# Three more load slots in pass 2, in memory that held h's low parts in pass 1

**Profile.** One profiled execution on the slowest core, in us unless ns is written; L12 is line 12 of the kernel. 1 busy time (PEld: TensorE's weight loads), 2 busy tenths in 40 slices (PEclk: granted clock), 3 DMA queues, 4 the chain that ended last, 5 costly groups with the idle time before them and its releaser, 6 DMA issues.

```text
span 443.8 us, 7543 instructions; the slowest of 8 cores (440.7 to 443.8 us)
## 1 busy us (share of the span) xinstructions
PE 426.2 (96%) x1914; PEld 331.6 (75%) x1914; DVE 367.8 (83%) x518; ACT 361.3 (81%) x455; POOL 0.8 (0%) x8
## 2 busy tenths in 40 slices
PE   1999999999999999999999999999999999999997
PEld 1545557778888878888877877878778687887896
DVE  1546647898899988999879999999899889899652
ACT  2565657799999979999998898988889889699532
POOL 0000000000000000000000000000000000000000
PEclk9999999999999999999999999999999999999999
DMA  7999999999999999999999989999999999994000
GB/s 202 323 319 339 303 345 326 346 302 344 320 341 317 339 317 338 315 337 335 302 285 292 276 260 299 319 351 325 338 319 339 320 332 313 315 315 181 2 0 25
DMA packets 36185, 128.84 MB, mean 290 GB/s; under 512 B 4272, under 2 KB 4784, under 8 KB 36144
## 3 DMA queue, kind: packets, MB, share of 16 engines
q1 hardware_dynamic: 36144, 128.35, 89.5%
HBM read 128.07 MB, written 0.26 MB: 289 GB/s over the span
## 4 chain that ended last, share of the span: by engine, by line
PE 79%; DMA 10%; DVE 5%; ACT 3%; issue 3%; DVEq 0%; SPq 0%; ACTq 0%
PE ps L907 20%; PE ps L901 19%; PE ps L902 19%; PE ps L894 9%; PE ps L860 6%; DMA raw<-adj_nat 6%; PE ps L922 3%; DMA raw<-adj_t 3%; PE ps L821 2%; PE ps L951 1%; DMA x<-x_in 1%; ACT hi L669 1%; DVE lo_slot L807 1%; DVE own L795 1%; ACT own L584 1%
## 5 line engine op out<-in xcount | busy, mean ns | idle before, releaser
L669 ACT ACTIVATE hi<-raw 128x1024 fp32r<-128x1024 f32 x212 | 217.6, 1051 | 37.9 <-DMA raw<-adj_nat 18.8
L901 PE MATMUL ps<-hi,s_hi 128*128 128x512 f32 x240 | 99.0, 413 | 0.0
L902 PE MATMUL ps<-hi,s_lo 128*128 128x512 f32 x240 | 93.8, 391 | 0.0
L807 DVE TENSOR_TENSOR lo_slot<-raw,hi 128x1024 fp32r<-128x1024 f32 x72 | 87.8, 1220 | 5.5 <-ACT hi L669 4.0
L901 PE MATMUL ps<-hi,node_hi 128*128 128x512 f32 x214 | 88.8, 415 | 0.0
L902 PE MATMUL ps<-hi,node_lo 128*128 128x512 f32 x214 | 83.5, 390 | 0.0
L902 PEld LDWEIGHTS ps<-hi,s_lo 128*128 128x128 f32 x240 | 45.2, 188 | 10.2 <-issue 1.7
L901 PEld LDWEIGHTS ps<-hi,s_hi 128*128 128x128 f32 x240 | 45.1, 188 | 10.2 <-issue 1.7
L807 DVE TENSOR_TENSOR node_lo<-raw,hi 128x1024 fp32r<-128x1024 f32 x35 | 42.7, 1219 | 10.0 <-PE ps L907 7.1
L901 PEld LDWEIGHTS ps<-hi,node_hi 128*128 128x128 f32 x214 | 40.2, 188 | 11.2 <-issue 3.5
L902 PEld LDWEIGHTS ps<-hi,node_lo 128*128 128x128 f32 x214 | 40.2, 188 | 9.9 <-issue 2.4
(11 more groups left out here) (90 smaller groups left out, 555.3 us busy)
## 6 DMA issues: line engine op xcount, KB each, us to landing
raw<-adj_nat SPq DMA_DIRECT2D x128, 512.0 KB, 11.5
raw<-adj_t SPq DMA_DIRECT2D x112, 512.0 KB, 9.3
x<-x_in SPq DMA_DIRECT2D x3, 512.0 KB, 12.4
x<-x_in SPq DMA_DIRECT2D x2, 256.0 KB, 6.2
out<-x SPq DMA_DIRECT2D x2, 128.0 KB, 1.7
w_sb<-w_in SPq DMA_DIRECT2D x1, 64.0 KB, 8.8
b_sb<-b_in SPq DMA_DIRECT2D x1, 64.0 KB, 11.3
ev_sb<-evals SPq DMA_DIRECT2D x1, 16.0 KB, 11.0
```

Source lines behind the costliest of these rows:

```text
L669: nc.scalar.activation(hi_of(u), source(u), ACT.Copy).then_inc(hi_done, 1)
L807: nc.vector.tensor_tensor(lo_of(u), source(u), hi_of(u).bitcast(F32), ALU.subtract).then_inc(lo_done, 1)
L901: nc.tensor.matmul(ps[:, bank, :], still_hi[:, tile, :], moving, start=first, stop=False)
L902: nc.tensor.matmul(ps[:, bank, :], still_lo[:, tile, :], moving, start=False, stop=False)
```

**Old kernel.**

- time, median of 3: 444.39 us (442.55, 444.41, 444.39)
- the profiled execution: 445.29 us; span of its slowest core 443.8 us, of the others 440.7 to 443.5 us
- TensorE (PE) busy: 426.2 us (96%)
- VectorE (DVE) busy: 367.8 us (83%)
- ScalarE (ACT) busy: 361.3 us (81%)
- loads and stores: 128.84 MB, mean 290 GB/s
- issues of `raw` loads: pass 1: 1.5 to 211.3 us; pass 2: 213.0 to 400.3 us
- granted TensorE clock: 0.999 to 1.000 on all cores

**Reference program.**

```python
h = jnp.maximum(_layernorm(x, axis=-1), 0.0)          # x: (4096, 128), adj: (4096, 4096), f32
x_spec = jnp.einsum('nk,nc->kc', adj, h)              # pass 1
coefs = jnp.exp(-evals * t_eff)[:, None]
x = x + jnp.einsum('nk,kc->nc', adj, coefs * x_spec)  # pass 2
h = jnp.maximum(_layernorm(x, axis=-1), 0.0)
sens = jnp.exp(-(1.0 / adj - 1.0) ** 2 / (2.0 * 0.5 * 0.5))
weights = jnp.where(adj < 1.0, sens, 0.0)
x = x + weights @ (h @ W + B)                         # messages
```

**Modification.** The tensor `node_lo` (low parts of h, 16 KB a partition) is read by the last product of pass 1 and held, in pass 2, one lo slot (its last 8 tiles) and the low parts of three blocks of messages. Its first 12 KB now also carry another name, `more_raw`: three load slots of 4 KB. The messages' low parts move to blocks 3 to 5 of `node_hi`. Pass 1's loads use the ten old slots as before. In pass 2 a load of a split unit goes to whichever of 13 slots is free first, one of a whole unit to one of the ten; the first load into each new slot waits for the last unit of pass 1.

```diff
+MESSAGE_LO = 3
+MORE_RAW = 3
+def raw_slots():
+    free_at = [-1] * RAW + [H_END] * MORE_RAW
+    user = [None] * (RAW + MORE_RAW)
+    uses = [0] * (RAW + MORE_RAW)
+    slots, before, nth_use = [], [], []
+    for n, u in enumerate(LOADED):
+        fit = range(RAW if is_whole(u) or UNITS[u][0] == SPECTRUM else RAW + MORE_RAW)
+        slot = min(fit, key=lambda k: (free_at[k], k))
+        slots.append(slot)
+        before.append(user[slot])
+        uses[slot] += 1
+        nth_use.append(uses[slot])
+        free_at[slot], user[slot] = u, u
+    return slots, before, nth_use
+RAW_SLOT, RAW_BEFORE, RAW_USE = raw_slots()
...
-    node_lo = sb("node_lo", [P, TILES, C], F32R)
+    with nc.sbuf_tensor("node_lo", [P, TILES, C], F32R) as node_lo:
+        pass
+    more_raw = sb("more_raw", [P, MORE_RAW, UNIT])
+    sb("node_lo_rest", [P, TILES * C - MORE_RAW * UNIT])
...
-        return raw[:, NTH_LOADED[u] % RAW, :]
+        slot = RAW_SLOT[NTH_LOADED[u]]
+        return raw[:, slot, :] if slot < RAW else more_raw[:, slot - RAW, :]
...
-            eng.wait_ge(raw_here[NTH_LOADED[u] % RAW], 16 * (NTH_LOADED[u] // RAW + 1))
+            eng.wait_ge(raw_here[RAW_SLOT[NTH_LOADED[u]]], 16 * RAW_USE[NTH_LOADED[u]])
...
-                if n >= RAW:
-                    before = LOADED[n - RAW]
+                before = RAW_BEFORE[n]
+                if before is None and n >= RAW:
+                    sp.wait_ge(unit_used, H_END + 1)
+                elif before is not None:
                     wait_split(sp, before)
...
-                    nc.vector.tensor_tensor(block_of(node_lo, nth), messages_of(m), block_of(node_hi, nth).bitcast(F32),
+                    nc.vector.tensor_tensor(block_of(node_hi, MESSAGE_LO + nth), messages_of(m), block_of(node_hi, nth).bitcast(F32),
...
-                                multiply(half, k, node_lo[:, first + k, :], moving, 1, 3)
+                                multiply(half, k, node_hi[:, BLOCK * MESSAGE_LO + first + k, :], moving, 1, 3)
```

More of the change, by code:

```diff
@@ L314, in build_program @@
     w_here = sem("w_here")
-    raw_here = [sem(f"raw_here{i}") for i in range(RAW)]
+    raw_here = [sem(f"raw_here{i}") for i in range(RAW + MORE_RAW)]
     own_turned = sem("own_turned")
@@ L545, in _ @@
                     src = adj_t[UNITS[u][1] - 1, UNITS[u][2]]
-                sp.dma_start(raw_of(u), src).then_inc(raw_here[n % RAW], 16)
+                sp.dma_start(raw_of(u), src).then_inc(raw_here[RAW_SLOT[n]], 16)
             for half in range(HALVES):
```

**Outcome.** The kernel needs nearly the same time, 0.35% less.

Over 20 runs of each, the changed kernel takes 442.87 us (median; 441.62 to 444.31) and the kernel before 444.38 us (442.55 to 445.56). The ratio is 0.9965, with a 95% interval of 0.9954 to 0.9977: 1.5 us or 0.35% faster, within the half per cent. The range of the prediction, 440.0 to 444.8 us, holds it; the forecast gain was 2 us.

What follows compares the result with a forecast made beforehand. Pass 2 was taken as near TensorE's own pace, held up by VectorE from 240 to 270 us and by transfers after 280 us. TensorE's gaps less VectorE's hold-ups gave 444.4 less about 2 us: 442.3 us, range 440.0 to 444.8 us.

Steps and rivals of the forecast that it cites:

- The lead is gathered early and spent late: Pass 2: three slots let loads be issued while VectorE is behind, 240 to 270 us; that lead is spent after 280 us.
- ScalarE's waits for loads: Pass 2 after 280 us: ScalarE waits for a load eleven times, 5.0 us in all; most of it should go.
- The size of the lead: Up to 4.8 us at 1.6 us a unit; usable: idle transfer time 240 to 270 us, some 2 us, and a little around.
- Visible gaps of TensorE: Pass 2 after 280 us: 1.74 us of gaps, perhaps as much hidden in waiting matmuls, counts for the end.
- The term taken off for VectorE: Deducted from TensorE's gaps: what VectorE still holds up, being 8.1 to 9.0 busy in those stretches; no separate size given.
- The sum: Whole kernel: 444.4 less about 2 us, predicted as 442.3 us.
- The stretch before 280 us: Part of pass 2 limited by VectorE, full from 240 to 270 us; claimed to gain nothing.
- The way to a slower kernel: Earlier loads stretch VectorE's and ScalarE's instructions or other cores' transfers: 446 us; chance of over 0.5% slower 0.07.

**Why the prediction was right, and where its sizes were off.**

The kernel got 1.5 us faster, 444.38 to 442.87 us. The main cause: the waits for loads in pass 2, which stopped ScalarE and through it TensorE, are gone. Pass 2 took 208.9 to 211.6 us by core before and takes 208.3 to 208.6 us now; with half of pass 2's traffic left out and the ten old slots it takes 208.3 to 208.7 us, so no wait for a load is left. The slots act early: from 233 to 300 us VectorE is busy 66.6 of 67 us and gives slots back late, and with 13 slots the loads go on meanwhile. They gather a lead: data that has landed before it is needed. The gain shows from 300 to 360 us, where TensorE on core 3 is busy 60.00 us instead of 58.14.

- **The lead is gathered early and spent late: right.** With the new slots open only to loads issued up to about 283 us, pass 2 took 208.3 to 208.5 us on all cores (ratio to the kernel before 0.9940, on another chip). Open only from 295 us on, they gave nothing (ratio 0.9996, 0.9979 to 1.0013; pass 2 up to 210.3 us). With the memory laid out as in the change but the slots unused, the ratio was 0.9987 (0.9971 to 1.0003), and pass 2 had a mean of 209.4 us over the cores (209.9 before, 208.5 with the change). So 0.9 of the 1.4 us that pass 2 gained go with the use of the slots; the other 0.5 us isn't told apart from the rest of the change or from the spread between executions.
- **ScalarE's waits for loads, 5.0 us on the slowest core, mostly go: right.** In the profiled executions they fell from 28.6 us on the eight cores together to nothing.
- **The size of the lead: too small.** The prediction took the idle transfer time from 240 to 270 us, some 2 us, which fits the DMA share (0.91 and 0.92). The bytes say more. Against its own 325 GB/s, the 266 and 258 GB/s that it read lose 3.9 us in the two windows of 10 us alone (an estimate from these rates), and what was gained is of that size: the eight cores moved a mean of 300.9 GB/s from 233 to 300 us before and 322.0 GB/s after, and (322.0 - 300.9) GB/s x 67 us = 1.41 MB, or 2.7 units of 0.52 MB, or 4.4 us at 322 GB/s. With one new slot it was 309.6 GB/s, 1.1 units. So each slot was worth nearly its whole unit. That all of the 5.0 us of waits went rests on this larger lead: with one new slot open, ScalarE on core 3 still waited 3.1 us. By the Trainium skill, page "Perfetto Trace Analysis", section "Identifying the Most-Contended Engine", DMA is to be judged by HBM utilization, as the occupancy of 16 engines misleads. The traces agree: on core 0 the share from 233 to 300 us was 0.97 at 301 GB/s before and 0.98 at 323 GB/s after, and with the new slots unused it was 0.90 to 0.96 by core at 299 to 304 GB/s.
- **Visible gaps of TensorE, 1.74 us, and perhaps as much again hidden in matmuls that count as busy: right for the core that was read.** Core 3's visible gaps from 300 to 360 us were 1.86 us (58.14 busy of 60), and its pass 2 got shorter by 3.0 us (211.6 to 208.6). The term taken off for VectorE was too large: 3.5 us of gaps and a sum of 2 us leave it about 1.5 us, and core 3 gained 3.0 of the 3.5 us.
- **The sum, 2 us where 1.5 us was measured: the step that missed is taking one core's waits for the time of the program.** The time is that of the slowest of eight cores, and core 3 had one of the largest waits; the mean of pass 2 fell only by 1.4 us (209.9 to 208.5). Too much was taken off for VectorE and too much was expected of the other cores; the two misses pull against each other, and it is partly luck that the sum came so near. What is left of the spread between cores arises in pass 1, which the change doesn't touch: in the profiled execution after, core 1 ended it at 233.8 us, 2.5 us or more behind all the others, and with its 208.4 us of pass 2, a length like the others', it alone sets 442.2 us against 439.1 to 439.7.
- **The stretch before 280 us, limited by VectorE, gains nothing: right.** TensorE was busy 66.31 us from 233 to 300 us before and 66.33 us after, on core 3.
- **The way to a slower kernel, engines or other cores' transfers stretched by the earlier traffic: didn't come about.** On core 3 the remainder on VectorE took a mean of 1220 ns into `lo_slot` before and 1222 ns after, the rounding on ScalarE 1051 ns both times. From 300 to 360 us the eight cores moved a mean of 331.1 GB/s before and 334.0 GB/s after.

SyncE's waits show where the shortage of slots sits. These are its waits from 226 to 300 us on core 1, first in the kernel before:

```profile
SPq L492 <- DVE node_hi L807: 21.0, 12, 5.3
SPq L492 <- DVE lo_slot L807: 13.9, 12, 2.1
SPq L492 <- DVE node_lo L807: 9.8, 10, 2.0
```

In the changed kernel:

```profile
SPq L522 <- DVE node_hi L839: 15.7, 10, 5.3
SPq L522 <- DVE lo_slot L839: 13.8, 13, 2.1
SPq L522 <- DVE node_lo L839: 11.5, 10, 3.3
SPq L528 <- PE ps L926: 9.1, 3, 3.7
```

Loads still wait for VectorE's remainders, at most 5.3 us at a time (L839), and in all nearly as long as before (41.0 us in the first three rows, 44.7 before), but now with up to three more loads issued ahead. The Trainium skill, page "DMA: Bandwidth & Descriptors", section "Anatomy of one DMA — SWDGE (gpsimd) path", states that the DMA engines don't wait on semaphores, the issuing sequencer does, before dispatch. The section describes loads that GpSimd issues, while here SyncE issues them; the trace agrees for these: the waits for a free slot stand on SyncE's queue, 41.0 us of them for VectorE.

**What to carry to other kernels.**

A wait for a load at one time can be the debt of an earlier stretch: look for where the bytes per microsecond dipped before it and who held the slots then. Slots pay only if they are free in that earlier stretch (early slots alone brought pass 2 to its full gain, late ones brought nothing), so memory that is dead only for that while is enough, and one slot may bring most of it. Size the lead by GB/s, and the end by the slowest of all cores, with the waits of every one of them read: once the waits are gone, what is left of the spread between cores here is that of pass 1.

**What the runs showed that was not expected.**

With equal work and next to no waits for loads, the cores are the same to within 0.4 us over some 208.5 us of pass 2, on both chips. Nearly all of the spread that is left between cores arose in pass 1, which ended at 230.5 to 233.8 us in the changed kernel. There ScalarE still waited 16.5 to 20.6 us for loads by core, and the core that ended last waited longest; but in the kernel before the core that ended pass 1 last had the shortest of these waits (16.9 us), so what sets this spread stays open. A DMA share near full hid a rate 7% lower: 0.97 at 301 GB/s against 0.98 at 323 GB/s on core 0. With the half-size loads the eight cores moved nearly the same bytes from 233 to 300 us, 152 to 159 GB/s, at shares from 0.49 to 0.67: the share doesn't tell the bytes.
